# A post-norm decoder layer on eight cores: cross-attention scores from stacked rows, two buffers of x2 transposed, and new orders of work

**Trace summary.** How to read it: one execution, slowest core, us unless ns; L and a number is a source line. 1 busy time by engine, 2 the same in 40 slices (tenths; PEclk the granted TensorE clock), 3 DMA queues, 4 the chain that set the end, 5 groups by cost and what they waited for, 6 DMA issues and landing times.

```text
span 302.1 us, 6572 instructions; the slowest of 8 cores (296.9 to 302.1 us)
## 1 busy us (share of the span) xinstructions
PE 271.7 (90%) x2344; PEld 243.2 (81%) x2344; DVE 170.2 (56%) x569; ACT 202.0 (67%) x758; POOL 85.9 (28%) x81
## 2 busy tenths in 40 slices
PE   8889999999699999999999999997999869985950
PEld 8778999878598878989989998985887757875940
DVE  1666425465444665496463554666546962675385
ACT  3698866677669898877679787763798546821420
POOL 1021332010704214162313333243255323610430
PEclk9999999999699999999999999996899966997895
DMA  7998410005000012000000110000000010000000
GB/s 176 305 328 236 100 37 0 4 0 155 4 2 1 20 35 73 0 3 2 1 2 1 55 35 2 2 1 2 1 0 2 1 37 1 0 37 0 0 37 35
DMA packets 6800, 13.08 MB, mean 43 GB/s; under 512 B 752, under 2 KB 1264, under 8 KB 6768
## 3 DMA queue, kind: packets, MB, share of 16 engines
q1 hardware_dynamic: 6768, 12.67, 14.3%
HBM read 11.61 MB, written 1.05 MB: 42 GB/s over the span
## 4 chain that ended last, share of the span: by engine, by line
PE 67%; DVE 15%; issue 8%; ACT 6%; DMA 2%; POOL 1%; POOLq 0%; SPq 0%; DVEq 0%; ACTq 0%
PE bank_y L312 12%; PE bank_qk L307 11%; PE bank_hc L307 6%; PE bank_pt L307 6%; PE bank_pt L467 5%; PE bank_scores L369 4%; PE bank_scores L312 4%; PE bank_hc L380 4%; DVE count L901 3%; PE bank_pv L484 3%; PE bank_y L307 3%; ACT e_sb L610 3%; PE bank_qk L441 2%; DMA pT<-in_weights 2%; PE bank_qk L421 2%
## 5 line engine op out<-in xcount | busy, mean ns | idle before, releaser
L984 POOL TENSOR_TENSOR p_sb<-p_sb,rsum 128x512 f32<-128x512 f32 x32 | 34.8, 1089 | 75.8 <-DVE rsum L870 75.8
L663 ACT ACTIVATE p_sb<-p_sb,negmax 128x128 f32<-128x128 f32 x128 | 49.7, 394 | 2.9 <-DVE negmax L863 2.6
L610 ACT ACTIVATE e_sb<-bank_scores,negmax 128x128 f32<-128x128 f32 x128 | 44.9, 382 | 3.9 <-PE bank_hc L380 2.1
L863 DVE CUSTOM_DVE_ANT_0 p_sb<-bank_scores,tbias 128x128 f32<-128x128 f32 x128 | 29.3, 286 | 26.1 <-PE bank_scores L312 12.4
L992 POOL TENSOR_TENSOR h_lo<-h_sb,h_hi 128x512 fp32r<-128x512 f32 x16 | 21.6, 1350 | 46.6 <-ACT h_hi L692 30.9
L961 POOL TENSOR_TENSOR vn<-v_sb,rsum 128x512 f32<-128x512 f32 x16 | 17.1, 1066 | 50.0 <-DVE rsum L804 50.0
L610 ACT ACTIVATION_READ_ACCUMULATOR e_sb<-bank_scores,negmax 128x1 f32 x128 | 28.4, 222 | 0.0
L798 DVE TENSOR_REDUCE negmax<-bank_scores 128x8 f32<-128x1024 f32 x16 | 19.4, 1215 | 12.0 <-PE bank_scores L369 12.0
L670 ACT COPY pT<-bank_pt 128x512 f32<-128x512 f32 x28 | 16.5, 588 | 12.4 <-PE bank_pt L467 12.4
L663 ACT ACTIVATION_READ_ACCUMULATOR p_sb<-p_sb,negmax 128x1 f32 x128 | 24.6, 192 | 0.0
L891 DVE TENSOR_TENSOR h_sb<-r_sb 128x512 f32<-128x512 f32 x16 | 11.7, 731 | 18.6 <-ACT r_sb L687 18.6
(11 more groups left out here) (164 smaller groups left out, 791.3 us busy)
## 6 DMA issues: line engine op xcount, KB each, us to landing
pT<-in_weights SPq DMA_DIRECT2D x5, 256.0 KB, 5.6
r_sb<-in_weights SPq DMA_DIRECT2D x5, 256.0 KB, 9.4
c_raw<-in_cT SPq DMA_DIRECT2D x4, 256.0 KB, 5.0
x<-in_weights SPq DMA_DIRECT2D x4, 256.0 KB, 8.4
x_res<-in_x SPq DMA_DIRECT2D x4, 256.0 KB, 5.3
out<-mem SPq DMA_DIRECT2D x4, 256.0 KB, 2.0
side_sb<-in_side SPq DMA_DIRECT2D x1, 768.0 KB, 12.1
first_sb<-in_xT SPq DMA_DIRECT2D x3, 256.0 KB, 7.6
```

Of the source, the lines that this page charges most:

```text
L610: last = act.activation(e_sb[:, s, hh, b, :], SS[:, hh, s * T + b * P:s * T + (b + 1) * P], ACT.Exp, bias=negmax1[:, hh, s, b:b + 1], accu ...
L663: last = act.activation(p_sb[:, j % 2, h, :], p_sb[:, j % 2, h, :], ACT.Exp, scale=-1.0, bias=negmax2[:, j % 2, h:h + 1], accum_out=sums2[ ...
L863: last = dve.tensor_tensor_reduce(p_sb[:, j % 2, h, :], SS[:, h // 2, at:at + P], tbias[:, g % 2, b, :], -1.0, LARGEST, ALU.add, ALU.min, ...
L984: pool.tensor_tensor(p_sb[:, j % 2, :, :], p_sb[:, j % 2, :, :], rsum2[:, j % 2, :].unsqueeze(2).to_broadcast([P, REP, P]), ALU.mult)\
```

**Starting point.**

- time, median of 3 runs: 303.64 us (303.18 to 319.19)
- profiled execution: 303.86 us; span of its slowest core 302.1 us
- spans of the 8 cores: 296.9 to 302.1 us
- PE (matmul): 271.7 us busy, 90%
- PEld (weight load, beside PE): 243.2 us, 81%
- ACT (ScalarE): 202.0 us, 67%
- DVE (VectorE): 170.2 us, 56%
- POOL (GpSimd): 85.9 us, 28%
- DMA: 13.08 MB, most of it in the first 35 us
- chain that ended last: PE 67%, DVE 15%, issue 8%, ACT 6%

**Computes.**

```python
# x: (64, 128, 256), ctx_1024: (64, 128, 256)
x = _layernorm(x + _L0_attn_ref(x, ...))
x = _layernorm(x + _L0_xattn_ref(x, ctx_1024, ctx_1024, ...))
x = _layernorm(x + _L0_ffn_ref(x, ...))
# cross-attention
q = (query @ Wq).reshape(B, S, H, D).transpose(0, 2, 1, 3)      # H = 16, D = 16
k = (key @ Wk).reshape(B, S, G, D).transpose(0, 2, 1, 3)        # G = 4
k_rep = jnp.repeat(k, n_rep, axis=1)
scores = jnp.einsum('bhqd,bhkd->bhqk', q, k_rep) * SCALE
scores = scores + time_bias[:, None, :, :]
scores = scores + (1.0 - mask[:, None, None, :]) * -1000000000.0
w = jax.nn.softmax(scores, axis=-1)
# feed-forward
h = jnp.square(jax.nn.relu(jnp.einsum('bsd,fd->bsf', x, W_fc)))
y = jnp.einsum('bsf,df->bsd', h, W_proj)
# five steps: mem = 0.9*mem + y - (mem > 1); the result is the share of steps with mem > 1
```

**Modification.** The high and low parts of queries and keys are copied by transfers from SBUF to SBUF into `q_stack` and `k_stack`, where the three terms lie below each other: (low, high, high) against (high, low, high), 3 x 32 = 96 rows. One product on 96 rows then takes the place of three on 32. A call of `scores_x` covers half as much as before (two products), with each of the two score banks tracked on its own. There are 24 such transfers per group, 32 rows of 2 KB each, and the splits of a group wait for the transfers of the group before. The keys are projected once per pair of rows, not per four heads, so the key projection has half the products. The transposed x2 has two buffers. The counts are written into `mem`, and the tile `count` is gone. The call lists of all engines are new; cut here to their beginnings and ends and to the parts around the last group.

```diff
+ROWS = 2 * XD
+TERMS = 3
+SIDE_COLS = DC * D + DC * P + DC * D
+STACK_DMAS = 16 * 2 * TERMS
...
-        kz_hi, kz_lo = sb("kz_hi", [2, DC, T], F32R), sb("kz_lo", [2, DC, T], F32R)
+        kz_hi, kz_lo = sb("kz_hi", [2, T], F32R), sb("kz_lo", [2, T], F32R)
+        k_stack, q_stack = sb("k_stack", [KV, 2, T], F32R), sb("q_stack", [KV, DC, T], F32R)
...
-        x2T_hi, x2T_lo = sb("x2T_hi", [DC, T], F32R), sb("x2T_lo", [DC, T], F32R)
+        x2T_hi, x2T_lo = sb("x2T_hi", [2, DC, T], F32R), sb("x2T_lo", [2, DC, T], F32R)
...
-        mem, count = (sb(n, [G, D]) for n in ("mem", "count"))
+        mem = sb("mem", [G, D])
...
+                    src = hi if part else lo
+                    sp.dma_start(dst[n * ROWS:(n + 1) * ROWS].bitcast(F32), src[at * ROWS:(at + 1) * ROWS].bitcast(F32)).then_inc(done, 16)
+
+            def keys_stacked(g):
+                sp.wait_ge(kz_evac, g + 1)
+                sp.wait_ge(s2_mm, past(UNITS * g))
+                for t in range(DC):
+                    for kv in (2 * t, 2 * t + 1):
+                        stack_rows(k_stack[:, kv], kv, kz_lo, kz_hi, (1, 0, 1), k_stacked[t])
+
+            def queries_stacked(g, jp):
+                sp.wait_ge(q2_evac, g + 1)
+                sp.wait_ge(s2_mm, past(UNITS * g))
+                for r in (jp, 2 + jp):
+                    stack_rows(q_stack[:, r], r, q2_lo, q2_hi, (0, 1, 1), q_stacked[jp])
+
+            piece(15); piece(16); piece(17); piece(18); piece(19); piece(20); piece(21); piece(22); x_parts_in(2)
+            piece(23); mask_in(1); context_in(1); keys_stacked(0); residual_in(1); queries_stacked(0, 0)
+            queries_stacked(0, 1); mask_in(2); context_in(2); x_parts_in(3); residual_in(2); queries_stacked(1, 0)
+            keys_stacked(1); queries_stacked(1, 1); residual_in(3); mask_in(3); context_in(3); keys_stacked(2)
+            queries_stacked(2, 0); queries_stacked(2, 1); keys_stacked(3); queries_stacked(3, 0)
+            queries_stacked(3, 1); result_out(0); result_out(1); result_out(2); result_out(3)
+
             sp.wait_ge(out_stored, 16 * GROUPS)
...
                 use_bank("QK", kz_evac, g + 1)
-                for t in range(DC):
-                    for c in range(DC):
-                        last = pe.matmul(QK[:, t * T:(t + 1) * T], wk2_sb[:, c, t * P:(t + 1) * P], c_raw[:, c, :],
-                                         start=(c == 0), stop=(c == DC - 1))
+                for c in range(DC):
+                    last = pe.matmul(QK[:, 0:T], wk2_sb[:, c, :], c_raw[:, c, :], start=(c == 0), stop=(c == DC - 1))
...
-            def scores_x(e):
-
-                g, r = divmod(e, STEPS)
-                b, jp = divmod(r, 2)
-                if r == 0:
-                    pe.wait_ge(q2_evac, g + 1)
-                    pe.wait_ge(kz_evac, g + 1)
-                use_bank("SS", s2_read, 2 * e + 2)
+            def scores_x(j):
+
+                g, r = divmod(j, UNITS)
+                b, jp, t = r // 4, r // 2 % 2, r % 2
+                pe.wait_ge(k_stacked[t], STACK_DMAS * (g + 1))
+                pe.wait_ge(q_stacked[jp], STACK_DMAS * (g + 1))
+                use_bank(f"SS{t}", s2_read, j + 1)
                 tok = slice(b * P, (b + 1) * P)
-                for t in range(2):
-                    for kvl in range(2):
-                        rows = slice(kvl * HD + jp * 2 * XD, kvl * HD + (jp + 1) * 2 * XD)
-                        last = add_product3(SS[:, kvl, t * T:(t + 1) * T], [q[rows, t, tok] for q in (q2_hi, q2_lo)],
-                                            [k[rows, :, t, tok] for k in (kz_hi, kz_lo)], True, True,
-                                            tile_position=(rows.start, 0))
+                for kvl in range(2):
+                    last = pe.matmul(SS[:, t, kvl * T:(kvl + 1) * T], q_stack[0:TERMS * ROWS, 2 * kvl + jp, t, tok],
+                                     k_stack[0:TERMS * ROWS, 2 * t + kvl, :, tok], start=True, stop=True)
                 last.then_inc(s2_mm, 1)
...
-            weighted_values(6); weighted_values(7); scores_self(15); context_self(14); heads_out(1, 1); ffn_down(2)
-            attn_out(13); weights_T(16); v_proj(15); scores_x(9); x2_transposed(1); attn_out(14); weights_T(17)
-            ffn_up(4); ffn_down(3); context_self(15); values_and_times(3); attn_out(15); weights_T(18); scores_x(10)
-            weighted_values(8); weights_T(19); ffn_up(5); scores_x(11); x1_transposed(3); weighted_values(9)
-            weights_T(20); queries(3); ffn_down(4); weights_T(21); keys(3); ffn_up(6); heads_out(2, 0); weights_T(22)
...
-            weights_T(24); ffn_down(5); heads_out(2, 1); weights_T(25); ffn_down(6); ffn_down(7); scores_x(14)
-            x2_transposed(2); weights_T(26); weights_T(27); ffn_up(8); scores_x(15); weighted_values(12)
-            weighted_values(13); weights_T(28); ffn_up(9); ffn_up(10); weights_T(29); heads_out(3, 0); ffn_down(8)
-            weighted_values(14); ffn_up(11); weights_T(30); weights_T(31); ffn_down(9); weighted_values(15)
-            heads_out(3, 1); ffn_down(10); ffn_down(11); x2_transposed(3); ffn_up(12); ffn_up(13); ffn_down(12)
-            ffn_up(14); ffn_down(13); ffn_up(15); ffn_down(14); ffn_down(15)
...
+            context_self(13); scores_x(15); ffn_down(1); weights_T(12); heads_out(1, 0); attn_out(13); weights_T(13)
+            qk_proj(30); weighted_values(6); scores_self(14); qk_proj(31); v_proj(14); ffn_up(2); v_proj(15)
+            weights_T(14); scores_x(16); scores_x(17); context_self(14); weights_T(15); values_and_times(3)
+            scores_self(15); weighted_values(7); attn_out(14); heads_out(1, 1); weights_T(16); ffn_up(3); scores_x(18)
+            scores_x(19); weights_T(17); keys(3); context_self(15); scores_x(20); ffn_down(2); scores_x(21)
+            weights_T(18); attn_out(15); x2_transposed(1); weights_T(19); scores_x(22); ffn_down(3); ffn_up(4)
+            weighted_values(8); scores_x(23); weights_T(20); weighted_values(9); x1_transposed(3); ffn_up(5)
+            queries(3); heads_out(2, 0); weights_T(21); ffn_up(6); ffn_down(4); weighted_values(10); weights_T(22)
+            ffn_down(5); weights_T(23); ffn_up(7); scores_x(24); weighted_values(11); scores_x(25); ffn_down(6)
+            heads_out(2, 1); scores_x(26); scores_x(27); ffn_down(7); weights_T(24); weights_T(25); x2_transposed(2)
+            scores_x(28); scores_x(29); weighted_values(12); ffn_up(8); ffn_up(9); ffn_up(10); weights_T(26)
+            ffn_up(11); weights_T(27); scores_x(30); ffn_down(8); weighted_values(13); scores_x(31); ffn_down(9)
+            weights_T(28); heads_out(3, 0); weights_T(29); ffn_down(10); ffn_down(11); weighted_values(14)
+            weights_T(30); weights_T(31); weighted_values(15); heads_out(3, 1); x2_transposed(3); ffn_up(12)
+            ffn_up(13); ffn_up(14); ffn_up(15); ffn_down(12); ffn_down(13); ffn_down(14); ffn_down(15)
 
 
...
                 act.wait_ge(kr_mm, g + 1)
-                act.wait_ge(s2_mm, past(STEPS * g))
+                for t in range(DC):
+                    act.wait_ge(k_stacked[t], past(STACK_DMAS * g))
                 for jl in range(2):
-                    last = act.mul(kz_hi[:, jl, :, :], QK[:, :].rearrange("p (t k) -> p t k", t=DC),
-                                   kmask_sb[:, jl:jl + 1])
+                    last = act.mul(kz_hi[:, jl, :], QK[:, 0:T], kmask_sb[:, jl:jl + 1])
...
                 act.wait_ge(q2_mm, g + 1)
-                act.wait_ge(s2_mm, past(STEPS * g))
+                for jp in range(2):
+                    act.wait_ge(q_stacked[jp], past(STACK_DMAS * g))
                 act.copy(q2_hi[:, :, :], QK[:, :].rearrange("p (t q) -> p t q", t=DC)).then_inc(q2_part, 1)
...
                 act.wait_ge(x2t_mm, g + 1)
-                act.wait_ge(h_mm, past(STEPS * g))
-                act.copy(x2T_hi[:, :, :], PV[:, :].rearrange("p (c t) -> p c t", c=DC)).then_inc(x2t_hi, 1)
+                act.wait_ge(h_mm, past(STEPS * (g - 1)))
+                act.copy(x2T_hi[:, g % 2, :, :], PV[:, :].rearrange("p (c t) -> p c t", c=DC)).then_inc(x2t_hi, 1)
 
...
                 act.wait_ge(h_square, past(c - 1))
+                act.wait_ge(h_part, past(c - 1))
                 act.activation(flat(r_sb[:, c % 2]), hidden_bank(c)[1][:, :], ACT.Relu).then_inc(h_relu, 1)
 
...
                 for jl in range(2):
-                    last = dve.scalar_tensor_tensor(kz_lo[:, jl, :, :], QK[:, :].rearrange("p (t k) -> p t k", t=DC),
-                                                    kmask_sb[:, jl:jl + 1], kz_hi[:, jl, :, :].bitcast(F32), ALU.mult,
-                                                    ALU.subtract)
+                    last = dve.scalar_tensor_tensor(kz_lo[:, jl, :], QK[:, 0:T], kmask_sb[:, jl:jl + 1],
+                                                    kz_hi[:, jl, :].bitcast(F32), ALU.mult, ALU.subtract)
                 last.then_inc(kz_evac, 1)
...
             def x2_rest(g):
```

(92 more changed lines are left out.)

137 lines of the change are left out of this document (55 added, 82 removed).

**Predicted.** PE was taken to bound the kernel, busy for 271.7 us of a span of 302.1. The sum was 303.6 - 10.4 (products) - 6 (orders) + 2 (transfers), about 289, and 288 us with a little clock; range 280 to 297.

**After the run.** Run time went down by 4.1%.

| | before | after |
|---|---|---|
| time, median | 303.97 us | 290.15 us (289.95 to 291.78) |
| ratio, 95% interval | | 0.9585 (0.954 to 0.963) |
| span of the slowest core | 302.1 us | 288.1 us |
| mean granted clock of that core | 0.938 | 0.972 |
| PE busy | 271.7 us | 255.6 us |

A forecast was written before the change was run, and what follows sets the result against it.

The forecast's parts named there:

- the saved products: Cross scores and key projection on PE: fewer products save 6.9 us and 3.5 us, together about 10.4 us.
- the orders: New call order: counting before the last residual saves about 3 us, a shorter wait at 240 us 3 to 5; 6 summed.
- the transfers: Between splits and scores: 2 us for the first six, 4 to 6 for twelve; 1 to 3 us showing in all.
- PE work that is taken away in the dense middle comes off nearly one for one: Middle of the kernel, PE hardly idle: removed PE work shortens the time by nearly its full length, about 10.4 us.
- The term for the scores: Cross scores: four 96-row products take 0.48 us against 0.91 for twelve; 0.43 us less, 16 times, 6.9 us.
- The halved key projection: Key projection on PE: falls from 1.73 us to half, saving 3.5 us over four groups.
- The strongest way to the other side: Stacked rows land late on the shared queue; each group waits 4 us, PE's clock falls, ending at about 305 us.
- The step about the counts: End of the kernel: five counting steps before x2T_lo move ahead of the last residual, so about 3 us go.
- The similar wait at 240 us: PE's wait behind spikes at 240 us shrinks, with some clock given back: 3 to 5 us.
- 288 with a little clock: Whole kernel: the sum of about 289 us becomes 288 through a slightly higher granted clock.

**Why the time came out as forecast, and which steps did not.**

The measured 290.15 us lie 2 us from the forecast of 288. The direction and the size are right, but the make-up is not: the forecast gave the saved products 10.4 us, the orders 6 and the clock 1, less 2 for the transfers, and the runs show 4.7 us for the products and about 8 for the rest. That the sum came out is luck, since the two errors largely cancel.

**The main cause is the new orders of work, not the stacked product.** With every saved product put back (each 96-row product and each key projection done twice) the kernel still took only 0.974 of the time before. So everything else gives 2.6 points of the 4.15, about 8 us, and the products 1.5 points, 4.7 us (0.9 to 2.1 points). Of everything else the second buffer of transposed x2 was tried and gives nothing. The key splits, which are half as long (1.7 us less on ScalarE and 2.1 us on VectorE over the whole kernel), the two score banks tracked apart and the counts written into `mem` were not tried alone; the new orders are what is left, and they are the only large change.

What they give is seen on TensorE. With the products put back, and in the mean of the eight cores, the span is 7.3 us shorter than before the change: 4.7 us of it is busy time (267.9 to 263.2 us), although the work is not less, and the mean granted clock rises from 0.955 to 0.975; 2.7 us is idle time (31.2 to 28.5 us). On the slowest core before, the clock was 0.82 and 0.80 from 72 to 90 us, behind a wait of 2.8 us for GpSimd, 0.63 from 205 to 212 us, behind a wait of 2.3 us for VectorE, and 0.72 from 240 to 250 us; after the change all three stretches run at 1.00.

How much each of these waits is worth is not shown. Moving just four calls in the old kernel gave 0.983 (0.976 to 0.989), 5.2 us, but by the starts of x2T_lo only 0.7 us of it had come by groups 0 and 1, whose waits two of the moves were aimed at, and 4.1 us by group 3. The wait of 2.3 us came back as long at the next call, and the clock behind it stayed low (0.83 from 205 to 220 us in the mean of the eight cores, 0.86 before). Taking a wait off one place is not enough; the whole list around it has to have work ready, and which parts of the new lists do that was not taken apart.

The Trainium skill, "TensorE: Matmul & The Clock Gate", section "Part 1: The HAM clock gate", says that the granted clock follows how busy the engine has been just before; the traces here agree, with 0.82 and 0.63 behind waits of 2.8 and 2.3 us on the slowest core, and 1.00 on two cores that waited only 1.1 us in the first of these places.

**The step "PE work that is taken away in the dense middle comes off nearly one for one" failed.** By the chain the products put back are 11 us (7.7 us of scores, 3.4 us of keys), by TensorE's busy time 8.7 us, and they cost 4.7 us. Against the kernel with one buffer of transposed x2, which ran beside it, TensorE's idle time was 3.1 us shorter in the mean of the eight cores: that part of the work fell into gaps. It delays the start of x2T_lo by 2.0 us for group 0, by 4.9 us for group 1 and by 5.3 us for group 3; most of the work, 7.9 of the 8.7 us, lies ahead of the second of these. So even the dense middle had gaps to take it: a high share of busy time said which engine was the busiest, not that each microsecond of it was on the path. From 185 to 197 us, for one, the chain of waits runs through ScalarE, which is busy for 18.7 of the 20 us from 180 to 200.

**The term for the scores, 0.43 us a pair, was right only where the two calls stand side by side.** Four 96-row products took 0.47 us against 0.91 us for the twelve of 32 rows. But the new lists often part the two calls, and a call alone often took 0.43 us for its two products, which leaves nearly nothing of the saving. The small products had been cheap: twelve in 0.91 us is 0.076 us each, where full products take 0.12; in the trace they start in six pairs, 0.12 us from pair to pair. The Trainium skill, "TensorE: Matmul & The Clock Gate", section "Part 3: Packing small matmuls — row/col tiling", says that products in different row groups of the array run beside each other; the pairs and the 0.076 us agree with that. The halved key projection gave 3.4 us of work, as forecast (3.5).

**The transfers were underpriced, and for the larger part hidden.** The forecast had 4 to 6 us for twelve of 64 KB, scaled from one store of 256 KB that landed in 2.0 us. The landing was right (2.0 us). What was missed is the issue: 0.59 us of SyncE's queue for each, one behind the other, so 7.6 us for twelve and 15 us for a group of 24, landing not included. The trace of the kernel before already had issues of 0.33 to 0.7 us for its loads, and the forecast did not look. In the new orders TensorE waited only 1.5 us for them by its row of waits, within the 1 to 3 us of the forecast. That row is not all: the chain of waits after the change runs through two long rows of issues, from 68 to 76 and from 118 to 130 us, and through a mask that landed late behind the first. From 100 to 200 us TensorE of the slowest core idles 5.2 us, where it idled 0.4 us before; how much of this is the transfers was not tried. The Trainium skill, "DMA: Bandwidth & Descriptors", section "Issuing engines are not separate DMA queues", calls the time to initiate a DMA usually small beside the DMA itself. For one transfer the trace agrees, 0.59 us against a landing of 2.0; for twelve the landings overlap and the issues do not, and 7.6 us of issues are the larger part.

**The strongest way to the other side was real, in the old orders.** It said that the stacked rows land late, one by one on the queue, with 4 us of wait per group and 305 us in all. The stacking put into the old orders, with each transfer right behind its split on the queue, took 352.9 us, a ratio of 1.159: in the last group 16 us lie between the low part of the queries and the first scores, most of it 24 issues in a row. The new orders put the projections, and with them the transfers, far enough ahead of the scores. Without them the stacked product, with the queue as it was laid out in that run, lost 48 us; a part of that is loads that stood behind the transfers.

**The step about the counts named the wrong place.** The forecast saw five counting steps ahead of the last x2T_lo, 3 us, and took them for saved because the new order does them before the last residual. They are still on the chain after the change, only a few steps earlier (start us, us, what, in the kernel after):

```profile
250.93 0.70 DVE mem L915
...
254.56 0.70 DVE mem L923
...
256.52 0.60 DVE x L892
...
262.96 2.93 PE bank_y L327 x12
```

The rows show it: counts from 250.93 us, the last residual right behind them at 256.52, and twelve products of the last group in 2.93 us, as before. From group 2's x2T_lo to group 3's the new kernel takes 31.1 us, the old one took 29.2. TensorE waits there 3.6 us for the normed x2, where it waited 3.4 us for x2T_lo before. Counts do matter: put back in both late places of the new kernel they cost 4.5 us, about 2 of them at group 2. In the old orders, moving them alone gave only 1.5 us (0.9952). The similar wait at 240 us did shrink, as forecast: TensorE is busy for 8.63 of the 10 us from there, where it was busy for 5.67.

**The clock was undersized.** "288 with a little clock" allowed 1 us. The slowest core's mean granted clock went from 0.938 to 0.972, the mean of the eight cores from 0.955 to 0.974. With all the products back the slowest core's TensorE was busy for 6.9 us less than before the change, and in the mean of the eight cores 4.7 us less. This and the overpriced products cancelled, and so the sum held.

**The second buffer of transposed x2** has no part in it: with one buffer the ratio was 0.9584, against 0.9585 with two. In the new lists ScalarE's last relu of a group stands ahead of the next group's copy, and that relu waits for the products that read the buffer, so the copy never had to wait for them.

**What to carry to other kernels.**

Before pricing saved work on the busiest engine at one for one, look at which stretches of the chain it is in; putting the work back into the finished kernel is an edit of a few lines that shows it, and here it returned 4.7 us for 9 to 11. Look for gaps of 2 to 3 us whose wait is on a cheap call of another engine in the wrong place in its list: the clock was low behind them on most cores here, and four moved calls were worth 5 us. Then look again, since one of these gaps came back as long at the next call. Many small transfers are a queue first: count their issues one behind the other, and what else stands on that queue, before the bytes.

**What was not expected of the hardware.**

- A transfer of 64 KB from SBUF to SBUF (32 rows of 2 KB) held the issuing queue for 0.59 us (median; 0.57 us in the old orders), while the late loads of the kernel before, 256 KB each, held it mostly for 0.33 to 0.43 us (one 0.63, one 0.99). The cost does not follow the bytes. What sets it was not tried.
- A call of two 96-row products took 0.25 us in one place and 0.43 to 0.44 us in others at the same granted clock; four in a row took 0.47, eight 0.95. The call of 0.25 us stood between full products, two of 0.43 us beside products on 64 columns. So in this trace what stands around a short run of products matters as much as their number. Why was not tried.
